# Two groups of sequences in one program, fewer changes of TensorE tile shape, new issue order

**Trace summary.** The page is one execution under the profiler, slowest core; times in us unless marked ns, Lnnn a source line. Parts: engine busy times, 40 slices in busy tenths (PEclk is TensorE's granted clock), DMA queues, the critical chain, the costliest instruction groups (busy, mean ns, idle before and its releaser), DMA issues. The chain is left out here.

```text
span 988.1 us, 19298 instructions
## 1 busy us (share of the span) xinstructions
PE 872.8 (88%) x7160; PEld 592.9 (60%) x7160; DVE 661.2 (67%) x2455; ACT 525.5 (53%) x1160; POOL 209.3 (21%) x533
## 2 busy tenths in 40 slices
PE   1688998988999999998857899898899999999977
PEld 1356666656677875555334566666666877655644
DVE  5587778787657566546527878787976575664563
ACT  0377787877423343434526768786862333442453
POOL 6212222213211111003112222312231121110220
PEclk9999899999899999997677999999999999999979
DMA  5000000000000000000000000000000000000000
GB/s 186 1 2 1 2 1 2 2 2 1 2 2 1 2 1 1 2 1 1 1 14 1 2 1 2 1 1 2 2 1 2 2 1 1 2 1 1 1 1 12
DMA packets 3556, 6.47 MB, mean 7 GB/s; under 512 B 2777, under 2 KB 2921, under 8 KB 3201
## 3 DMA queue, kind: packets, MB, share of 16 engines
q1 hardware_dynamic: 2946, 4.67, 1.6%
q0 software_dynamic: 512, 0.53, 0.2%
HBM read 4.59 MB, written 0.52 MB: 5 GB/s over the span
## 5 line engine op out<-in xcount | busy, mean ns | idle before, releaser
L1225 DVE TENSOR_REDUCE nm<-both 128x2 f32<-128x512 f32 x256 | 169.4, 680 | 35.6 <-PE both L537 33.9
L943 ACT ACTIVATE pr<-both 128x512 f32<-128x512 f32 x256 | 143.5, 607 | 13.2 <-PE both L554 11.8
L537 PE MATMUL both<-rT 128*128 128x256 bf16 x512 | 98.6, 287 | 12.6 <-DVE nm L1225 7.4
L554 PE MATMUL both<-rT 128*128 128x256 bf16 x512 | 96.4, 280 | 10.9 <-ACT pr L943 5.9
L1497 POOL TENSOR_SCALAR var<-mv 128x2 f32<-128x2 f32 x104 | 23.0, 221 | 345.3 <-DVE mv L1129 185.9
L1498 POOL TENSOR_TENSOR rstd<-var,minus_half 128x2 f32<-128x2 f32 x120 | 84.6, 705 | 9.8
L498 PE MATMUL both<-resident,hT 128*128 128x64 f32 (+3 forms) x384 | 73.1, 314 | 9.9 <-ACT hT L906 6.0
L930 ACT COPY rT<-both 64x1024 bf16<-64x1024 bf16 x64 | 64.4, 1006 | 26.4 <-PE both L507 25.5
L507 PE MATMUL both<-eye_b,vb 128*128 128x128 bf16 x768 | 61.3, 232 | 14.7 <-POOL vb L1524 10.3
L498 PEld LDWEIGHTS both<-resident,hT 128*128 128x128 f32 x384 | 58.4, 205 | 25.0 <-ACT hT L906 9.2
L537 PEld LDWEIGHTS both<-rT 128*128 128x128 bf16 x512 | 43.4, 102 | 44.7 <-DVE nm L1225 21.0
(11 more groups left out here) (229 smaller groups left out, 1918.6 us busy)
## 6 DMA issues: line engine op xcount, KB each, us to landing
resident<-packed SPq DMA_DIRECT2D x1, 2728.0 KB
resident<-packed SPq DMA_DIRECT2D x1, 621.6 KB
pr<-packed SPq DMA_DIRECT2D x1, 512.0 KB
out<-h SPq DMA_DIRECT2D x8, 64.0 KB
tokens<-table,ids POOLq DMA_INDIRECT x16
rT<-nmT SPq DMA_DIRECT2D x16, 4.0 KB
rT<-nmT SPq DMA_DIRECT2D x8, 1.0 KB
pr<-packed SPq DMA_DIRECT2D x1, 102.0 KB
```

The source lines that it names most:

```text
L537: last = pe.matmul(by_turns[n % 2][:, t * S:(t + 1) * S], qTa[c][:, n // 2, t * P:(t + 1) * P], kT[c][:, n // 2, n % 2, :], start=True, st ...
L554: last = pe.matmul(by_turns[n % 2][:, t * S:(t + 1) * S], kT[c][:, n // 2, n % 2, t * P:(t + 1) * P], qTb[c][:, n // 2, :], start=True, st ...
L943: eng.activation(pr[c][:, n, :], by_turns[n % 2][:], ACT.Exp, scale=TOK_HD ** -0.5).then_inc(sig["exp"][c], 1)
L1225: dve.tensor_reduce(nm[c][:].rearrange("p (t h) -> p t h", t=TILES)[:, :, n], by_turns[n % 2][:].rearrange("p (t s) -> p t s", t=TILES), X ...
```

**Starting point.**

| | before |
|---|---|
| time, median of 3 runs | 991.19 us (990.31 to 991.73) |
| time of the profiled execution | 989.78 us |
| its span | 988.1 us |
| mean granted TensorE clock | 0.949 |
| PE busy | 872.8 us (88%), 7160 matmuls |
| PE weight loads busy | 592.9 us (60%) |
| DVE busy | 661.2 us (67%), 2455 instructions |
| ACT busy | 525.5 us (53%), 1160 instructions |
| POOL busy | 209.3 us (21%), 533 instructions |

**Reference program.**

```python
h = emb[x] + positions                                  # [8, 256, 64]
for l in range(4):                                      # 8 heads of 8
    w = softmax(q(h) @ k(h).T / sqrt(8)); att = w @ v(h)
    h = layernorm(h + att @ wo[l] + bo[l])
    h = layernorm(h + relu(h @ w1[l] + b1[l]) @ w2[l] + b2[l])
h = h + causal_attention(layernorm(h))                  # 8 heads of 64, softmax over the causal half
h = h + gqa_block(layernorm(h))                         # 4 heads of 16, rotary, causal, then a mixture:
#   weights = top 2 of softmax(flat @ router), 8 experts, hidden 170
#   out += weights[:, e] * ((silu(flat @ w1[e].T) * (flat @ w3[e].T)) @ w2[e].T)
h = h + attention(layernorm(h))                         # 1 head of 64
h = h + gelu_mixture(layernorm(h))                      # top 2 of 8 experts, hidden 128, exact gelu
```

**Patch.** The loop over the two groups, its two blocks per round and the clearing of the semaphores go. Each chain's generator runs its program twice, for its first and its second sequence, with semaphore counts that go on. The output is stored from `s_` instead of `h`, so that `h` can take the next sequence. The causal mask is added by four 64-row matmuls (`masked_halves`) instead of two 128-row ones in the attention with 8 heads; the gelu mixture's gates are spread by 64-row matmuls from two copies of the gates; the features for both halves of the array come from one transpose and two ScalarE copies instead of four matmuls with column tiles and one copy; the blocks of the silu mixture's hidden units are ordered so that the split tiles come last. Generators have fewer `yield`s, and all five tables are new.

```diff
 TURNS = {
     "PE": (
-        "0123000000000000000110000001100111110020000200001111110000110021100301132022322022322322112211333331"
...
+        "0000100010001001221101010010132003121220002200232130223311013103131312131132210223102231302223132230"
...
-    hidden = lambda w: np.pad(w, pad).reshape(HID_TILES * P, D)
+    def hidden(w):
+        w = np.pad(w, pad)
+        return np.concatenate([w[:, :P].reshape(EXPERTS * P, D), w[:, P:].reshape(-1, D)], axis=0)
...
+            @block.scalar
+            def _(eng):
+                eng.wait_ge(loaded, 16 * n_loads)
+                for half in (slice(0, D), slice(D, P)):
+                    for k in range(2):
+                        mine = slice(D * k, D * k + D)
+                        eng.copy(eye_rows[half, k], eye[mine])
+                        for turned, name in enumerate(("later", "later_t")):
+                            for a in range(2):
+                                eng.copy(later_rows[half, k, turned, a], w(name)[mine])
...
             wait("xn", TILES + 1)
-            for t in range(TILES):
-                for a in range(2):
-                    last = pe.matmul(bs[D * a:D * a + D, t * P:(t + 1) * P], xn[c][:, t, :], eye, start=True, stop=True,
-                                     tile_position=(0, D * a))
-            last.then_inc(sig["turned"][c], 1)
-            yield
-            wait("hT")
+            turn(xn[c], bs)
+            yield
+            wait("hT", 2)
+            feats = (hT[c][0:D], xT[c][D:P])
...
+            def masked_halves(turned):
+
+                for k in range(2):
+                    for dst, r in halves:
+                        blocks = dst[:].rearrange("p (a b) -> p a b", a=2)[:, :, 0:P]
+                        last = pe.matmul(blocks, eye_rows[r, k], later_rows[r, k, turned], start=False, stop=(k == 1),
+                                         tile_position=(r.start, 0), skip_group_check=True)
+                return last
...
-                for dst in by_turns:
-                    last = masked(dst, 0)
+                last = masked_halves(0)
                 last.then_inc(sig["scores"][c], 1)
...
-                        last = pe.matmul(banks[k % 2][D:P, a * S:(a + 1) * S], sel_b[:, e * P:e * P + D], gT[c][:],
-                                         start=True, stop=True, tile_position=(0, D))
+                        last = pe.matmul(banks[k % 2][:, a * S:(a + 1) * S], sel_b[0:D, e * P:(e + 1) * P], gT[c][0:D],
+                                         start=True, stop=True, tile_position=(0, 0))
...
-                        pe.matmul(b[:, S:2 * S], sel_b[:, e * P:(e + 1) * P], gT[c][:], start=True, stop=True
-                                  ).then_inc(sig["wide"][c], 1)
+                        pe.matmul(b[:, S:2 * S], sel_b[D * a:D * a + D, e * P:(e + 1) * P], gT[c][D * a:D * a + D],
+                                  start=True, stop=True, tile_position=(D * a, 0)).then_inc(sig["wide"][c], 1)
...
+                if g > 0 and l == 0:
+                    dve.wait_ge(sig["stored"][c], 16 * g)
...
+        def passes(program, eng, c):
+            for g in range(PASSES):
+                yield from program(eng, c, g)
+
+        def chains(program, eng):
+            return [passes(program, eng, c) for c in range(CHAINS)]
+
+        with nc.Block() as block:
+            @block.tensor
+            def _(pe):
+                in_turns(chains(pe_chain, pe), turns["PE"])
...
-        with nc.Fori(0, BATCH // CHAINS) as g:
-            with nc.Block() as block:
...
-                    for c in range(CHAINS):
-                        sp.wait_ge(sig["stored"][c], FIRST["stored"] + 16)
-
-            with nc.Block() as block:
-                @block.sync
-                def _(sp):
-                    sp.sem_clear(sig.numbers())
```

More of the change, by code:

```diff
@@ L45 @@
 CHAINS = 4
+PASSES = BATCH // CHAINS
 TOK_LAYERS, TOK_HEADS, TOK_HD = 4, 8, 8
@@ L66 @@
 SILU_ROUNDS = HID_TILES // 2
+GATE_COLS = D + 8
 GELU_ROUNDS = EXPERTS // 2
@@ L183 @@
 ]
-FIRST, HOLDER = {}, {}
+OWN = {"dve": 125, "exp": 42, "hT": 21, "kT": 13, "k_parts": 10, "max": 42, "mv": 26, "oT": 11, "o_turned": 7,
+       "pool": 21, "proj": 9, "qkv": 5, "rstd": 15, "scores": 84, "turned": 22, "values": 12, "stored": 16}
+FIRST, HOLDER, EACH = {}, {}, dict(OWN)
 for group in SHARED:
@@ L189, with __init__, at @@
         at += times
+    for name, times in group:
+        EACH[name] = at
 class Counts:
-    def __init__(self):
-        self.n = dict(FIRST)
+    def __init__(self, g):
+        self.first = {name: FIRST.get(name, 0) + g * each for name, each in EACH.items()}
+        self.n = dict(self.first)
+    def at(self, name, k):
+        return self.first[name] + k
     def __call__(self, name, k=1):
-        self.n[name] = self.n.get(name, 0) + k
+        self.n[name] += k
         return self.n[name]
     def now(self, name):
-        return self.n.get(name, 0)
+        return self.n[name]
 class Signals:
@@ L216, in __getitem__ @@
         return self.made[name]
[L218 to L222, removed]
 TURNS = {
     "PE": (
[L229 to L240, removed]
@@ new lines @@
+        "0213021032132131231232010231032003020310310030103021132101321022012121102310223122312313230320032131"
+        "0033230321311313110312320122201203132013323110032013232103212030132013320312013232303201213300212013"
+        "0310100100203112100320011003200310203122113302113001120021010300030022103320211232233012112313121113"
+        "1331020132201332233202313202231322330012030203120103003012120113210103100130101200020013022110322211"
+        "2022112131211301303213320321323212322220223012332133002133003033203302103201033212101131010301122301"
@@ new lines @@
+        "0122000200022310322110211013312133301123231130332202123212330222310323233120033103032102030200131032"
+        "1210311101031020123101220002002202312032110110233112230331113232031312230122232123312303230321303133"
+        "3021320323001313012321021021023102310213203123123123103201230230031010301310013202011020102201123211"
+        "2310231202231320330231003302313021332032311111330120212220120312300133302312311210302301223013201332"
+        "103212132302302311303212010313021201200113002113232232233333"
@@ new lines @@
+        "1131112011122001112222211223202330233122331103332333221132120330030023000000003131100111311201112201"
+        "1222221122232233003322003133133323323311110322302200001331323112112020220331031003010332002210111120"
+        "3112230223122023133313233123010312013012031201200113232320130011223300113320011223332203322103310000"
+        "2011000111300011100111230011022031132220322331213332223332213322300023002003000300021300111111111111"
+        "0200113223322332013232022311332223033221133212203003300002000200013211003111111310110212210122222222"
@@ new lines @@
+        "2000022202012110101003300000012123213332123111121213231313231121210220232320230202032203333333030130"
+        "1333001111122000222022101011010033202020120231031030313111211221133223132131112220022323232020200303"
+        "3333330013013033300010101122122220020111101113301212220323232332121122121213333300033233000200003300"
+        "3031101030110113111220210101222022221122121113323121200332332333200323203000303113000300031321233100"
+        "0122021101111112223123112113132022321230133232203212333330120133320331230120100311201301233001122223"
@@ new lines @@
+        "2233333030010121210001013103110000020210210210111111323232322330300322300220111000331131300111232322"
+        "2333000110001212010033222001333012220233310320201330001121213213131121212113332003222322330223032032"
+        "0232032131333001010110100001121210103032020200102321301303010311212121212313131311132220022222032203"
+        "0302022322233133103030300311313133122000022212020111010003322020212031031030313112121211233112321313"
+        "1212200223232320202003033333333330303011001111220100222022001101010313200220213023013013031112112211"
@@ new lines @@
+        "2311232312312131220202232323200003033333333330301301000000112121122220020111331101213232302133212022"
+        "2113333133221323132120002330003003003003011100011111212120111222220220021012121333113333223131220033"
+        "3223200200333001300100000333301120021010221102131231111222232312113211022133333012220212333330120133"
+        "3233102003010203213111121030322223112000032333002320301111011113301020202020010111212012121123333223"
+        "2323232003110222100013113303001112220011222333330101012223332233333232233333"
@@ new lines @@
+        "1133000022000331111002222111222113333223330033000011000002211112222111331122232323333333000001111122"
+        "2223330033000001122111113322222333330001112223330001110011020201002213231311332323232233001100223311"
+        "0000223300011110011122112233330022233322113300002200011113300221112222211330033223331133002200000331"
+        "1001122221112221133332233300330000110000022111122223311111232233322333330000011111222223333300000001"
```

(119 more changed lines are left out.)

173 lines of the change are left out of this document (41 added, 132 removed).

**Predicted.** The prediction took TensorE to bound the kernel while four chains are in flight. From 991.2 us it took 23 for the seam, 12 for the shapes and 5 for the order, giving 951 us, range 928 to 970.

**Outcome.** Faster: a run takes 8.2% less time than it did.

| | before | after |
|---|---|---|
| time, median | 991.46 us (4 runs) | 910.88 us (4 runs, 910.14 to 911.56) |
| ratio to before | | 0.9176 (0.914 to 0.9213) |
| span of the profiled execution | 988.1 us | 908.2 us |
| mean granted TensorE clock | 0.949 | 0.968 |
| PE busy | 872.8 us (88%) | 799.7 us (88%) |

What follows compares the result with a forecast made beforehand.

Steps and rivals of the forecast that it cites:

- the shapes: Tile shapes inside the TensorE-bound stretch: 12 us saved together, from the masked rounds and the gelu rounds.
- the masked rounds: Causal mask, 64 rounds: at least one saved shape switch each, at about 0.1 us, giving 6 us.
- the gelu rounds: Gelu mixture, 32 rounds: fewer switches and two gate matmuls side by side, 0.2 us each, giving 6 us.
- the added ScalarE copies: Copies that the change adds on ScalarE: claimed to fit in its idle time, with no cost priced.
- The seam: Between the two groups: each chain starts its second sequence at once, so 23 of 26 us lost come back.
- The order inside a group: New issue tables mix ScalarE-heavy and light stages evenly: perhaps 5 us more saved.
- The risk that the prediction named: Fixed table order leaves TensorE idle for 12% of 800 bounded us, not 6%: costs 50 us, about 1001 us; slower 0.04.

**Why the prediction was right on the direction and wrong on the size.**

**The main cause of the outcome is the tile shapes of TensorE's matmuls: 48.6 of the 80.6 us.** With the issue order held fixed and the groups kept apart, the kernel with the old shapes took 973.25 us and the one with the new shapes 924.63, on one chip; in the overlapped order the old shapes took 957.49 us against 910.88. The prediction gave the shapes 12 us, 6 for the masked rounds and 6 for the gelu rounds. That is the step that failed: two parts of the shapes were put at nothing, and one was priced at half.

**The silu mixture was left out.** The prediction gave nothing for the new order of the silu mixture's hidden units. It is the largest single part: with only these up projections put back the kernel took 945.71 us, 34.8 us more. Before, every third of the 12 tiles of 128 hidden units was mixed, with blocks of two experts: its w1 part was one 64x128 matmul that ran alone, while half the array stood unused, and its w3 part two 64x64 ones. Grouping the leftover blocks of 64 hidden units, one for each expert, into tiles of their own lets four 64x64 matmuls run side by side. A round with a mixed tile took 1.64 us, and a round without takes 0.86, 32 times, so 25 us. Counted over the whole trace, from each matmul's start to the next at full clock, TensorE needs 20 us less for this stage, and 22 us less when all shapes change. The rest of the 34.8 us is the clock: it stood at 0.79 and 0.88 in the two silu stages of that kernel and at 0.92 and 0.90 in the new kernel's, and over the whole execution that kernel lost 18 us more to it, of which shorter waits gave 4 us back. This was so in each of its executions: their mean clock was 0.937 to 0.949, and the new kernel's 0.966 to 0.968. The lower clock isn't tied to the mixed tiles alone: the kernel before has them too and had 0.97 there. Why the clock fell in one kernel and not in the other stays open.

The diff had it all: the line that packs the hidden units and the new branch in the up projections. What was missing was a count of the matmuls that run side by side in that stage, in which the kernel before spent 126 us with TensorE busy 96% of the time. The Trainium skill, TensorEngine Tiling (Array Packing), Available Configurations, lists 64x64 as four tiles and 64x128 as two. The traces agree: four 64x64 matmuls start within 0.02 us, and two 64x128 within 0.01.

**The transposed features were left out too.** The new kernel transposes them once, where the old shapes wrote both halves with column tiles. The prediction asked only whether the added ScalarE copies fit, and had no term for the matmuls; by the traces the change saves 6.5 us of matmul time. It wasn't run alone.

**A masked round's change of shape was priced at half.** The prediction took one cost of 0.1 us for a masked round, read from the start that follows the last 64-row matmul. With only the masks put back the kernel took 923.88 us, 13.0 us more (14.7 by the ratios to the kernel before on each chip), 0.20 us for a round against the 0.1 priced. The cost is paid on both sides of a border: an f32 matmul of 256 columns, which runs as two steps, takes 0.52 us to the next start instead of 0.43 when another shape follows, and the first step of a 64x128 matmul after the change takes 0.32 us to the next instead of 0.22. The Trainium skill, TensorEngine Tiling (Array Packing), Key Properties, says that a change of tiling mode drains TensorE; the traces agree in that the starts next to such a border come later than without one. For the gelu rounds 6 us were predicted, and that size was right in matmul time: a round went from 0.96 to 0.74 us, and the whole stage from 64.8 to 59.0 us. TensorE's waits in that stage grew by 3.3 us, so part of it may not have reached the total.

**The seam was about right.** Predicted were 23 us for starting the second sequences at once. The loop and its barrier gave 4.3 us (987.28 to 983.0), and the overlap 13.7 us with the new shapes and 15.8 us with the old, so 18 to 20 together, or up to 22 by the ratios. Most of it is the chains running out and filling again, not the barrier: without loop and barrier, but with the groups one after the other, the clock was still 0.61 over 35 us at the seam, and TensorE busy for 24.3 of them. How much of the loss is the clock and how much is idle time wasn't separated. Part of the agreement with 23 us is luck: the prediction counted matmuls and took all of 460 to 505 us as thin, but in the kernel before TensorE was busy throughout 480 to 500 us, with few and long matmuls, for half of it at a clock of 0.60:

```profile
480.00:490.00 10.00, 10.00 (x44) 3.73 (x42) 5.14 (x14) 5.68 (x15) 0.00 (x0) 0.60 0.00 0
490.00:500.00 10.00, 10.00 (x83) 6.27 (x81) 4.49 (x14) 4.21 (x11) 0.00 (x0) 1.00 0.01 2
```

**The order inside a group was worth somewhat more than allowed.** 5 us were given; the new order with groups apart and old shapes was 9.8 us faster than the old order, unrolled, with runs that overlap, so 5 us is not excluded. By the traces it shows in the four token layers, where no shape changed: the last transposed score matmul of the first group starts at 243.3 us in the kernel with the new order and at 253.8 in the one with the old.

Measured along one path from kernel to kernel it is 4.3 + 13.7 us for the seam, 48.6 for the shapes and 9.8 for the order, 76.4 us against the 40 predicted; the 4.2 us that are missing from 80.6 are the difference between the two chips' times for the kernel before. The risk that the prediction named, an order that leaves TensorE idle, did not come: from 60 to 460 us it was busy 365.6 us, so idle for 8.6% of the time where the kernel before was idle for 6.4%, and it did more matmuls (3326 against 3164).

**What to carry to other kernels.**

Where TensorE is the limit, go through every stage that the diff touches and write down which matmuls run side by side and where the shape changes; a stage that a change only repacks can hold the largest gain. When one shape is put back alone, compare the clock of the two kernels before giving the whole difference to the shape: here 18 of 34.8 us were lost to the clock. Charge a change of shape twice, on leaving and on coming back, here 0.20 us for a detour of two matmuls. A mixed tile is paid for twice over, once in array left unused and once in borders, so collect leftovers of one size and run them together.

**What was not expected of the hardware.**

- The cost of a shape change is not only at its border: the start after the first matmul of the new shape comes late too (in f32 with 256 columns 0.32 us instead of 0.22 for 64x128, and 0.27 instead of 0.22 for 64x64).
- Fewer columns alone cost nothing: from 128x128 matmuls to transposes of 128x64 operands, which the kernel issues without `tile_position`, and back, the starts were 0.109 us apart, as without a change (bf16, 256 columns). Going to a 64x128 tile took 0.202 us. Whether the array changes its tiling for such a transpose can't be seen in the trace.
- With only the silu tiles put back, the clock stood at 0.5 for a stretch of 31 us in which TensorE was busy 96% of the time; the rows of that kernel show it:

```profile
365.00:396.00 31.00, 29.70 (x112) 16.14 (x112) 14.38 (x48) 10.01 (x18) 2.55 (x10) 0.50 0.00 1
```
